# A macaron block: first and last stages reworked, the attention bias row one pair sooner, the second MoE's square on ScalarE

## The diff under test

The wide table of distances is loaded by the sync queue in eight pieces, not by GpSimd in one, and its exponential comes at step 16, not 14. The row addition and the two row loads after it move from the end of phase A to that place. The loads of the first query weights and the second key weights wait for the last transposition of phase A. The first key and query projections of phase B come before the weight copies, and GpSimd waits for the first of them. The bias row stands before pair 6, not after pair 7, and three query projections move behind it. In block 3 the four rows that are added again have buffers of their own in KT, and their additions come before the feed-forward's tiles; the third layer norm of a tile goes out at once, and the second MoE takes tiles 2 and 3 one by one. Its square is on ScalarE in all blocks. The router reduces the 16 weights' flags without the table of 8 experts, which is made after, and in block 3 the last tile's outputs stand in the middle of the router.

```diff
# phase_a
-        twd = s.dma("gpsimd", "wide", wide, self.widea_d)
+        twds = []
+        for j in range(0, WIDE, 496):
+            twds.append(s.dma("sync", "wide%d" % (j // 496), wide[:, j:j + 496], self.widea_d[:, j:j + 496]))
...
-                          wait=[tb, ta, twd])
+                          wait=[tb, ta] + twds)
+            trw = s.on("vector", ... tensor_add(self.XT[0:1, :], self.XT[0:1, :], self.GC[0:1, 0:D]) ...)
+            self.tok_row3 = s.dma("sync", "rc", ...); self.tok_gc = s.dma("sync", "gc", ...)
...
-            if k == 14:
+            if k == 16:
                 table()
             if k - ROW2 - 1 == 11:
-                for j, w in ((2, self.Wk_d), (3, self.Wq_d)):
+                self.tok_ring[2] = s.dma("gpsimd", "r2", as8(self.slot(2)), piece(self.Wk_d, 0, 0), ...)
             if k - ROW2 - 1 == 15:
+                self.tok_ring[3] = s.dma("gpsimd", "r3", as8(self.slot(3)), piece(self.Wq_d, 0, 0),
+                                         wait=x_left[10] + x_left[11] + [tr2[15]])
                 self.tok_wk1 = s.dma("gpsimd", "wk1", ...)
# phase_b: moved up, ahead of the first ring_load and the weight copies
+        for tq in range(4):
+            for _ in self.proj(s, "k", 0, tq):
+                pass
+        for _ in self.proj(s, "q", 0, 0):
+            pass
+        s.on("gpsimd", lambda e: e.nop(), wait=[self.tok_k[0]], inc=False)
         self.ring_load(s, self.tok_v_pe)
# proj_stream
         for p in range(1, 8):
+            if p == 6:
+                yield from self.out_row(s)
...
-            if p < 7:
+            if p < 6:
                 for tq in range(1, 4):
                     yield from self.proj(s, "q", p - 1, tq)
-        yield from self.out_row(s)
+        for tq in range(1, 4):
+            yield from self.proj(s, "q", 5, tq)
# post_rows
+        if b < 3:
+            txs[0] = self.x1_again(s, b, 0, XT[0], self.tok_xt_free)
+        else:
+            XT = [self.KT[:, 2 * D * k:2 * D * k + 2 * D].bitcast(F32) for k in range(4)]
+            for tt in range(4):
+                t = self.x1_again(s, b, tt, XT[tt], [self.q_used[31]])
+                txs[tt] = s.on("vector", lambda e, x=XT[tt]: e.tensor_add(x, x, gc[:, D:2 * D]), ...)
...
             late = tt, Y[tt], c, mv, t
+            if not self.lagging:
+                self.ln3_out(s, b, HTt, *late)
+                late = None
# post_fill
-        for lo in (0, 2):
+        for lo, hi in ((0, 2), (2, 4)) if b < 3 else ((0, 2), (2, 3), (3, 4)):
...
-                th = s.on("vector", lambda e, hf=hf: e.tensor_mul(hf, hf, hf), wait=[t])
+                th = s.on("scalar", lambda e, hf=hf: e.activation(hf, hf, AF.Square), wait=[t])
...
-                if b == 3:
-                    tflag = self.router(s, [tlt], 1)
...
+            if 4 * b + tt == 15:
+                tflag, table = self.router(
+                    s, [tlt], 1, lambda: [self.moe_out(s, b, tt, dh, *outs[dh]) for dh in range(2)])
+                bk = self.fill_bank()
+                self.tok_flag2 = self.router_flag(s, tflag, [self.bank_free[bk]], 1, self.bank(bk))
+                self.bank_free[bk] = self.tok_flag2
+                table()
# router: mid() is called behind the exponential; the flag's reduction is over rp1 + rw
-        v(lambda e: e.tensor_tensor(PR3, LT3, bc(self.v2), ALU.is_ge))
...
+        v(lambda e: e.tensor_add(self.rden, self.rp1, self.rw))
         fm = self.fm[:, k:k + 1]
-        return v(lambda e: e.tensor_reduce(fm, self.PR, AX.X, ALU.max))
+        t = v(lambda e: e.tensor_reduce(fm, self.rden, AX.X, ALU.max))
```

More of the change, by code:

```diff
@@ L244, in mm, with router @@
                                                  skip_group_check=True), wait=wait, inc=inc)
-    def router(self, s, wait, k):
+    def router(self, s, wait, k, mid=None):
         LT3 = self.LT.rearrange("p (t e) -> p t e", e=8)
@@ L264, in router @@
         te = s.on("scalar", lambda e: e.activation(self.rd, self.rd, AF.Exp), wait=[t])
+        if mid is not None:
+            mid()
         v(lambda e: e.tensor_single_scalar(self.rden, self.rd, 1.0, ALU.add), [te])
@@ L269, in router, with table @@
         v(lambda e: e.tensor_single_scalar(self.rw, self.rw, 1.0, ALU.is_ge))
-        v(lambda e: e.tensor_tensor(PR3, LT3, bc(self.v2), ALU.is_ge))
-        v(lambda e: e.tensor_tensor(PR3, PR3, bc(self.rw), ALU.mult))
-        v(lambda e: e.tensor_tensor(eq3, eq3, bc(self.rp1), ALU.mult))
-        v(lambda e: e.tensor_add(self.PR, self.PR, self.eq1))
+        v(lambda e: e.tensor_add(self.rden, self.rp1, self.rw))
         fm = self.fm[:, k:k + 1]
-        return v(lambda e: e.tensor_reduce(fm, self.PR, AX.X, ALU.max))
+        t = v(lambda e: e.tensor_reduce(fm, self.rden, AX.X, ALU.max))
+        def table():
+            v(lambda e: e.tensor_tensor(PR3, LT3, bc(self.v2), ALU.is_ge))
+            v(lambda e: e.tensor_tensor(PR3, PR3, bc(self.rw), ALU.mult))
+            v(lambda e: e.tensor_tensor(eq3, eq3, bc(self.rp1), ALU.mult))
+            v(lambda e: e.tensor_add(self.PR, self.PR, self.eq1))
+        return t, table
     def router_flag(self, s, t, bank_wait, k, ps):
@@ L554, in table @@
             tdp[0] = s.on("scalar", lambda e: e.activation(self.DP[:, :], wide, AF.Exp, bias=self.nmb, scale=self.ac),
-                          wait=[tb, ta, twd])
+                          wait=[tb, ta] + twds)
             self.tok_dp = tdp[0]
+            trw = s.on("vector", lambda e: e.tensor_add(self.XT[0:1, :], self.XT[0:1, :], self.GC[0:1, 0:D]),
+                       wait=[tr1a, tr1b])
+            self.tok_row3 = s.dma("sync", "rc", self.rowc_d, self.XT[0:1, :], wait=[trw])
+            self.tok_gc = s.dma("sync", "gc", self.GC.rearrange("p (r d) -> p r d", r=2),
+                                self.rows_d[4:6, :].unsqueeze(0).broadcast_to([128, 2, D]), wait=[trw])
         T1, UP, DOWN, ROW2, VAL = 2, 6, 11, 12, 17
@@ L585, in phase_a @@
             next(v, None)
-            if k == 14:
+            if k == 16:
                 table()
             if k - ROW2 - 1 == 11:
-                for j, w in ((2, self.Wk_d), (3, self.Wq_d)):
-                    self.tok_ring[j] = s.dma("gpsimd", "r%d" % j, as8(self.slot(j)), piece(w, 0, 0),
-                                             wait=x_left[4 + 2 * j] + x_left[5 + 2 * j])
+                self.tok_ring[2] = s.dma("gpsimd", "r2", as8(self.slot(2)), piece(self.Wk_d, 0, 0),
+                                         wait=x_left[8] + x_left[9])
             if k - ROW2 - 1 == 15:
+                self.tok_ring[3] = s.dma("gpsimd", "r3", as8(self.slot(3)), piece(self.Wq_d, 0, 0),
+                                         wait=x_left[10] + x_left[11] + [tr2[15]])
                 self.tok_wk1 = s.dma("gpsimd", "wk1", as8(self.HT[:, :]), piece(self.Wk_d, 0, 1),
                                      wait=x_left[12] + x_left[13])
-                tflag = self.router(s, [bank_free[2]], 0)
+                tflag, table_pr = self.router(s, [bank_free[2]], 0)
+                table_pr()
             if k - VAL == 14:
@@ L598, in phase_a @@
         self.tok_qz = s.on("gpsimd", lambda e: e.memset(self.QP[:, 0:2048], 0.0), wait=x_left[14] + x_left[15])
-        trw = s.on("vector", lambda e: e.tensor_add(self.XT[0:1, :], self.XT[0:1, :], self.GC[0:1, 0:D]),
-                   wait=[tr1a, tr1b])
-        self.tok_row3 = s.dma("sync", "rc", self.rowc_d, self.XT[0:1, :], wait=[trw])
         self.tok_gb = s.dma("sync", "gb", self.GB, self.rowc_d.broadcast_to([128, D]),
                             wait=[self.tok_row3] + x_left[15])
-        self.tok_gc = s.dma("sync", "gc", self.GC.rearrange("p (r d) -> p r d", r=2),
-                            self.rows_d[4:6, :].unsqueeze(0).broadcast_to([128, 2, D]), wait=[trw])
         self.tr2 = tr2
@@ L922, in post_rows @@
         self.put(("fin", b), t)
-        tx = self.x1_again(s, b, 0, self.tok_xt_free)
         gc = self.GC
+        XT = [self.XT[:, :]] * 4
+        txs = [None] * 4
+        if b < 3:
[4 more added lines that the diff above has]
+                t = self.x1_again(s, b, tt, XT[tt], [self.q_used[31]])
+                txs[tt] = s.on("vector", lambda e, x=XT[tt]: e.tensor_add(x, x, gc[:, D:2 * D]),
+                               wait=[t, self.tok_gc])
+                yield 1.22
         late = None
@@ L939, in post_rows @@
                 break
-            tx = s.on("vector", lambda e: e.tensor_add(self.XT[:, :], self.XT[:, :], gc[:, D:2 * D]),
-                      wait=[tx, self.tok_gc])
-            yield 1.22
+            if b < 3:
+                txs[tt] = s.on("vector", lambda e, x=XT[tt]: e.tensor_add(x, x, gc[:, D:2 * D]),
+                               wait=[txs[tt], self.tok_gc])
+                yield 1.22
             t = s.on("vector", lambda e, tt=tt, rs=c[2]: e.scalar_tensor_tensor(
-                Y[tt], Y[tt], rs, self.XT[:, :], ALU.mult, ALU.add), wait=[trs, tx])
-            if tt < 3:
```

(64 more changed lines are left out.)

## What the kernel has to compute

```python
x = x + 0.5 * ffn(layernorm(x))          # first MoE
x = x + attn(layernorm(x))               # attention block, below
x = x + 0.5 * ffn(layernorm(x))          # second MoE, same weights

def ffn(x):
    shared = square(relu(x @ Ws1)) @ Ws2             # 1024 -> 512 -> 1024
    p = trunc(softmax over the top 2 of x @ Wr)      # 8 experts: 0 unless a weight is exactly 1
    return shared + sum_e p[e] * (square(relu(x @ W1[e])) @ W2[e])

def attn(t):                             # 16 heads of 64, feed-forward of 4096
    s = (q @ k.T - dist_scale * |i - j|) / 8         # key position u is masked for heads h > u
    x = layernorm(t + softmax(s) @ v @ Wo + bo) * g1 + b1
    return layernorm(relu(x @ W1 + c1) @ W2 + c2 + x) * g2 + b2
```

## The kernel as it stood

| | us |
|---|---|
| median of 3 runs (lowest to highest) | 1446.87 (1446.06 to 1447.27) |
| the profiled execution's own time | 1446.01 |
| its span, slowest core (all cores) | 1442.9 (1429.0 to 1442.9) |
| PE busy | 1279.6 (89%) |
| ACT busy | 833.9 (58%) |
| DVE busy | 787.6 (55%) |
| chain that ended last: PE, DVE, ACT, issue, DMA | 70%, 9%, 7%, 7%, 3% |

### One profiled run, no edit

How to read it: one execution, slowest core, us unless ns; L and a number is a source line. 1 busy time by engine, 2 the same in 40 slices (tenths; PEclk the granted TensorE clock), 3 DMA queues, 4 the chain that set the end, 5 groups by cost and what they waited for, 6 DMA issues and landing times.

```text
span 1442.9 us, 20405 instructions; the slowest of 8 cores (1429.0 to 1442.9 us)
## 1 busy us (share of the span) xinstructions
PE 1279.6 (89%) x6458; PEld 616.9 (43%) x6580; DVE 787.6 (55%) x1272; ACT 833.9 (58%) x1173; POOL 38.3 (3%) x68
## 2 busy tenths in 40 slices
PE   3769879999989999999799999988999999789984
PEld 2334324444433644444346444444544444455442
DVE  5845314554457734459685443786834439680074
ACT  4555447777755766766557567665665666522311
POOL 1010200000000000000000000000000000000000
PEclk9979999999999999999999999999999999999997
DMA  9956999999923521314554222156431323685443
GB/s 229 210 109 133 167 127 128 133 118 128 137 61 106 157 96 64 120 62 147 182 154 146 67 87 92 55 179 201 135 121 62 110 77 85 191 248 176 149 140 109
DMA packets 115216, 187.66 MB, mean 130 GB/s; under 512 B 55822, under 2 KB 92692, under 8 KB 104088
## 3 DMA queue, kind: packets, MB, share of 16 engines
q1 hardware_dynamic: 86536, 154.74, 35.6%
q0 software_dynamic: 28560, 31.45, 17.9%
HBM read 178.86 MB, written 45.09 MB: 155 GB/s over the span
## 4 chain that ended last, share of the span: by engine, by line
PE 70%; DVE 9%; ACT 7%; issue 7%; DMA 3%; SPq 1%; another core or an unknown queue 1%; DVEq 0%; ACTq 0%
PE PS L243 70%; ACT EB L806 2%; DVE AT L846 1%; DMA HT<-SG 1%; DVE EB L812 1%; DVE sm L224 1%; DVE sm L226 1%; DMA VV<-x 1%; ACT RT L842 1%; ACT RT L840 1%; DMA Y<-SG 1%; ACT RT L843 1%; ACT H L1028 1%; SPq L66 1%
## 5 line engine op out<-in xcount | busy, mean ns | idle before, releaser
L806 ACT ACTIVATE EB<-PS 128x1024 bf16<-128x1024 f32 x512 | 520.6, 1021 | 312.7 <-PE PS L243 308.0
L812 DVE TENSOR_TENSOR EB<-EB,DP 128x1024 bf16<-128x1024 bf16 x512 | 352.0, 690 | 414.7 <-ACT EB L806 412.5
L243 PE MATMUL PS<-RG,H 128*128 128x512 bf16 x1251 | 306.7, 381 | 28.3 <-ACT H L1028 8.1
L243 PE MATMUL PS<-EB,VV 128*128 128x512 bf16 x988 | 298.5, 381 | 19.0 <-DVE AT L846 9.1
L243 PE MATMUL PS<-HT,RG 128*128 128x256 bf16 (+1 forms) x1647 | 283.3, 316 | 29.4 <-ACT H L1028 12.2
L243 PE MATMUL PS<-QP,KT 128*128 128x512 bf16 x1007 | 302.3, 380 | 5.4 <-ACT EB L806 3.0
L243 PEld LDWEIGHTS PS<-HT,RG 128*128 128x128 bf16 x1664 | 163.1, 99 | 137.8 <-issue 36.0
L243 PEld LDWEIGHTS PS<-RG,H 128*128 128x128 bf16 x1280 | 124.1, 98 | 186.3 <-issue 43.0
L243 PEld LDWEIGHTS PS<-QP,KT 128*128 128x128 bf16 x1024 | 99.9, 98 | 128.2 <-issue 10.0
L243 PEld LDWEIGHTS PS<-EB,VV 128*128 128x128 bf16 x1024 | 96.9, 98 | 126.7 <-issue 34.1
L1028 ACT ACTIVATE H<-PS,sm 128x256 bf16<-128x256 f32 (+1 forms) x176 | 98.3, 567 | 69.0 <-PE PS L243 68.7
(11 more groups left out here) (124 smaller groups left out, 825.7 us busy)
## 6 DMA issues: line engine op xcount, KB each, us to landing
RG<-wcW SPq DMA_DIRECT2D x64, 1024.0 KB, 5.4
RG<-wcWo SPq DMA_DIRECT2D x8, 1024.0 KB, 8.4
wcW<-W1a POOLq DMA_DIRECT2D x8, 1024.0 KB, 21.6
wcW<-W2a POOLq DMA_DIRECT2D x8, 1024.0 KB, 19.0
Y<-x1sp SPq DMA_DIRECT2D x16, 512.0 KB, 4.2
XT<-x1sp SPq DMA_DIRECT2D x16, 512.0 KB, 4.2
RG<-wcS SPq DMA_DIRECT2D x8, 1024.0 KB, 5.7
out<-Y SPq DMA_DIRECT2D x16, 512.0 KB, 3.3
```

Of the source, the lines that this page charges most:

```text
L243: return s.on("tensor", lambda e: e.matmul(out, lhsT, rhs, start=first, stop=last, skip_group_check=True), wait=wait, inc=inc)
L806: te = s.on("scalar", lambda e: e.activation(eb, po, AF.Exp, bias=-12.0, scale=1.0), wait=[tm, self.e_free[k], self.tok_consts])
L812: self.tok_p[k] = s.on("vector", lambda e: e.tensor_tensor(eb3, eb3, dp, ALU.mult), wait=[te, self.tok_dp])
```

## Measured

Change in run time: -1.8%.

The changed kernel takes 1421.43 us (median of four executions), against 1446.46 us for the kernel before. One of the four, at 1489.32 us, had one die at a lower clock, and such executions are left out of every range, ratio and comparison that follows. The other three took 1419.1 to 1422.2 us (median 1420.64). The ratio is 0.9822, with a 95% interval of 0.9803 to 0.9841: 25 to 26 us less, or 1.8%.

What follows compares the result with a forecast made beforehand. TensorE was taken to bound the middle, at over 90% busy, but not the two ends, with VectorE setting the pace at the end. The terms 15 + 6 + 4 + 14 = 39 us gave 1408 us, range 1394 to 1424.

Steps and rivals of the forecast that it cites:

- 15 for the wide constants: Opening: ScalarE's 13.79 us wait before the distance table goes, 13 us, plus some 2 us of granted clock.
- 6 for the transposes and the branch: Opening: holding back weight loads and copies shortens the last transpose (12.21 us) and ScalarE's stand (9.43 us), 6 us together.
- 4 for the bias row: End of projections: one pair sooner, key work fills TensorE's 8.5 us wait, but the burst still blocks VectorE: 4 us.
- 14 for the tail: End, VectorE sets the pace: additions about 5 us, last normalisation about 4, halved up-projection 2, last outputs before router 3.
- nothing for the square: Between the two ends, TensorE over 90% busy: moving the square to ScalarE should be worth nothing.
- the last tile's normalisation no longer waits behind others: Tail: part of the 14 us, worth about 4 us.

## Looking back

### Why the prediction was right in its direction and half as large again as the gain

The forecast was 39 us less, by 15 for the wide constants, 6 for the transposes and the branch, 4 for the bias row and 14 for the tail, and nothing for the square. Measured were 25 to 26 us.

**Main cause: the opening.** On the slowest core the first head pair ended 26.4 us sooner (237.1 to 210.7 us), more than the whole gain; by the medians of the cores it ended 15.8 us sooner. The opening has two halves. With the wide constants alone moved to the sync queue, and ScalarE's table from them made two steps later, the kernel took 0.9907 of the time before (13.5 us less): ScalarE had waited 8.0 to 18.1 us for them on seven cores, and this term was sized rightly. Whether the queue or the later step did it is not separated. With the weight loads and copies alone held back the kernel took 1436.8 and 1439.3 us, some 10 us less, and this half was forecast at "6 us of the two", of the transposes and of ScalarE's stand behind its branch. For the transposes the mechanism was right and the size too small: the last four landed after a median of 11.6 us beside those loads and 3.1 us without them. For the branch it was wrong: behind it ScalarE stood a median of 6.3 us in the kernel before and 8.6 us in the changed one, where the loads that had been held back ran during the stand. The two halves add up on the worst core (237 us to 224 and 225 us alone, 212 us together), as they would if they lie one after the other on the same chain.

**Tail: right mechanism, sized too high.** 14 us were forecast. The rework of the last stage alone gave a ratio of 0.9933, 9.7 us. Taking the additions out of VectorE's chain gave about 1.1 us for each tile. The forecast that "the last tile's normalisation no longer waits behind others", for 4 us, was wrong: in the changed kernel the normalisation in front of the last one waited in ScalarE's queue behind a relu of the first tiles that itself waited for TensorE, and VectorE stood 4.9 us for it. From the last output addition to VectorE's step behind that wait it took 8.7 us, against 8.9 us before.

**The square: the step that failed.** "The square's move to ScalarE should be worth nothing there" was argued from TensorE's busy share of over 90%. That is an average; at the end of a block ScalarE runs without a gap between exponentials, relus and squares. From pair 7 to pair 31 the changed kernel took 826.3 us against 820.8 (medians over cores). With the square alone put back on VectorE this was 823.0 us: the square cost some 3 us in the attention. The whole time fell to 0.9787 of before, an interval that overlaps that of the changed kernel, so the cost is shown by the rows and not by the times. Behind the attention no cost is shown: with the square back the tail fell from 33.5 to 31.6 us, but the stretch in front of it grew from 138.7 to 140.5 us.

**Most of what is left of the loss, 2 us, is TensorE's half clock.** In the changed kernel the first pair of block 3 follows a pause of TensorE, behind which the granted clock is at its lower level of 1.2 GHz. The first row of TensorE behind the pause, then busy times and granted clock by windows, changed kernel:

```profile
963.54 1.44 PE L243 MATMUL PS<-RG,H 128*128 128x512 bf16 x3 [3.37 <-DVE rt L1130]
```

```profile
960.00:964.00 4.00, 0.63 (x3) 0.21 (x3) 2.84 (x5) 1.77 (x3) 0.00 (x0) 0.76 0.95 255
964.00:968.00 4.00, 4.00 (x11) 1.44 (x10) 0.09 (x1) 1.02 (x1) 0.00 (x0) 0.50 0.96 357
```

(columns of a window: start and end, length, PE, PEld, DVE, ACT, POOL busy, granted clock, DMA share, GB/s). At the same place of the kernel before:

```profile
987.27 0.59 PE L243 MATMUL PS<-RG,H 128*128 128x512 bf16 x2 [2.54 <-DVE rt L1096]
```

```profile
984.00:988.00 4.00, 1.41 (x7) 0.52 (x7) 2.84 (x5) 1.54 (x2) 0.00 (x0) 1.00 0.88 225
988.00:992.00 4.00, 3.28 (x15) 1.32 (x15) 1.40 (x3) 2.05 (x2) 0.00 (x0) 1.00 0.88 302
```

Both have a pause, in which TensorE waits for VectorE's copy of the router's products; the clock falls to the lower level behind only one. The pauses are not alike. With the squares on ScalarE the pause was 3.4 us on all cores of the three kernels that have them there, and the clock fell behind it on 22 of 24 cores; with the squares on VectorE it was 2.5 us on all cores of the other five kernels, and the clock fell on 10 of 40. On every core the pair took 38.8 us where the clock did not fall and 40.3 to 41.8 us where it did. So the square lengthens the pause by 0.8 us, and with it alone put back on VectorE the median pair took 40.5 us, not 41.5. But behind the shorter pause the clock still fell on six of eight cores of that kernel, on two of eight with the held loads alone and with the last stage alone, and on none of the kernel before and with the wide constants alone: what decides it there was not settled. Core 6 lost more than the median from pair 7 to pair 31, 8.5 us. Its pairs 25 and 26 were 1.7 us longer each, pair 26 with a stretch at the lower clock (0.58 from 1040 to 1044 us), and no run says why.

**Bias row: 4 us forecast, 1 to 2 us measured.** The wait for the query eviction did fall from 8.5 to 2.7 us. Against it the row's load, issued 2.7 us before its use and not 21 us as at the old place, took 7.0 us to land, and VectorE stood 4.32 us for 4 KB. With the load issued early and nothing else changed, pair 5 took 33.0 us, not 36.1; with the row back at its old place pairs 5 to 7 took 92.1 us, not 90.5.

**The sum.** On the slowest core the span fell by 24.1 us: the opening gave 26.4 us, where 21 were forecast; the block with the bias row gave -0.4, where 4 were forecast; the rest of the attention took 8.5 us, where nothing was forecast; and the stretches from the end of the attention on gave 6.7 us, where 14 were. The forecast came within its range, near its upper end, because one term was too small and three were too large: that the errors cancelled in part is luck. The chance of 0.95 for faster was too sure. A change counts as faster here from 2% on, and the upper end of the stated range, 1424 us, is only 1.6% under the kernel before; the 1.8% measured count as the same, which was given 0.02.

### What to carry to other kernels

Before a cheap operation is moved to another engine, that engine's queue is read at the place where the operation lands, not by its share of the span: 0.42 us squares between exponentials cost some 3 us of the attention here. A load that nobody needs yet can still be expensive, when a transfer that everybody waits for shares the DMA engines with it; holding it back was here worth nearly as much, on the worst core, as taking away a wait of 8 to 18 us. A small load belongs well ahead of its use, and a change that moves the use can take that lead away: 4 KB took 7.0 us to land, and a lead of 2.7 us instead of 21 us left VectorE standing. Loads that are held back run at another place, which has to be read as well: here they ran while the engines stood behind their branches, and TensorE stood 5.5 us there, not 3.0 us.

### What was not expected of the hardware

The transposes are that sensitive: 3.1 us to landing without loads and copies of the software queue, 11.2 to 11.5 us beside them (medians on the slowest core), and up to 19.0 us when only the wide constants were moved. And the cores of one chip did not wait alike in the same code: the wait for the wide constants in the kernel before ranged from 8.0 to 18.1 us on the seven cores that had it, and pair 0 ended between 223.4 and 237.1 us; with both halves of the opening reworked, all eight cores were within 3 us (209.1 to 212.1 us), so the slowest core gained most. Behind the branch TensorE stood 1.74 to 2.95 us in the kernel before and 4.78 to 5.85 us in the changed one, with the held loads running at that moment.
